# Second layer's attention: a ring of five score banks once the maxima are done, and one pair of banks for the other jobs

## The chip, the cores and the metric

The kernel runs on one core of a Trainium2 chip. Its time is the device time of one execution in microseconds; the median of three timed runs is compared.

## What is computed

Two transformer blocks, each an attention and a mixture of experts with modulated norms and residuals. The change lies in the attention of the second block (x is 2 x 1024 x 128, 16 heads of 8):

```python
q = split_heads(lora_linear(x, wq, aq, bq))
k = split_heads(lora_linear(x, wk, ak, bk))
v = split_heads(lora_linear(x, wv, av, bv))
scores = jnp.einsum('bhqd,bhkd->bhqk', q, k) / jnp.sqrt(jnp.float32(HEAD_DIM))
causal = jnp.tril(jnp.ones((S, S), dtype=bool))
scores = jnp.where(causal, scores, -jnp.inf)
attn = jax.nn.softmax(scores, axis=-1)
ctx = jnp.einsum('bhqk,bhkd->bhqd', attn, v)
```

and then `x = x + ga * lora_linear(ctx, wo, ao, bo)`.

## The kernel before

`attend_narrow` works on 8 groups (2 sequences x 4 groups of 4 heads). For each group it first finds the lowest negated row maxima of the scores (`maxima`: TensorE writes scores with queries as rows, VectorE reduces them), turns them and sends them by DMA into spare rows of Q, so that the second computation of the scores (`scores`, keys as rows) is already shifted. ScalarE takes the exponential of each score (L1538, from `st` to `PT`), GpSimd masks the diagonal blocks (L1341), and TensorE multiplies with the values into one bank `pv` (`products`, L1482).

A step e is one block of 128 keys for one half (512) of the queries and the four heads of a group; a group has 12 steps, 4 for the first half and 8 for the second, and there are 96 steps. A diagonal block has only 512, 384, 256 or 128 columns of queries left. Steps 81 to 95 have the widths 384, 256, 128; 512, 384, 256, 128; 512 five times, 384, 256, 128. The maxima of a group run 16 steps ahead of its exponentials (`OFF`), and `products` two steps behind them (`PV_LAG`). Everything is issued in a fixed order by one loop over u, with e = u - OFF. For TensorE a turn of the loop is: scores of heads 0 and 1, a maximum, score of head 2, any turn or output that is due, products of step e - 2, score of head 3, a maximum, the turn of the lowest maxima. Maxima end at u = 95, so from step 80 on there are none, and from step 81 on no turn of the lowest either.

The eight banks of PSUM are two pairs `mx` (maxima and every turn and output, in alternation: `slot()`), three banks `st` (scores, a ring: score n = 4 e + head goes to bank n modulo 3) and `pv`. `PT` is a ring of three buffers. TensorE waits for the exponential that used a score's bank last:

```python
                n = 4 * e + heads[-1]
                if n >= RINGS:
                    pe.wait_ge(exped, n - RINGS + 1)
```

After the last step of a half ScalarE copies `pv` to `ctx` (L1545, in its order behind the exponentials of two steps later); the next half's first product waits for it. The copied context is turned (L1453), normalised by VectorE (L1618, L1621), and for the last group of a sequence turned again (L1461), copied (L1627), multiplied with the output weights (L1469) and added to x (L1634). These turns fall behind the third score of the steps 87 (for the half that ended with 83), 91 (87's), 93 and 95, and after the last step. A barrier ends the stage.

Of the kernel before, what the change touches and what calls it, by code (L numbers as in the profile page):

```python
# [12 lines left out]
ACT = mybir.ActivationFunctionType  # L13
# [5 lines left out]
P = 128  # L19
# [1175 lines left out]
def attend_narrow(core, c, w):  # L1195
# [8 lines left out]
    GROUPS = B * 4  # L1204
# [5 lines left out]
    N = GROUPS * STEPS  # L1210
    OFF = STEPS + 4
    PV_LAG, TURN, NORM, CTX, OUT = 2, STEPS, 4, 6, 8
    TOTAL = N + OFF + OUT + 1
    RINGS = 3
# [5 lines left out]
    def last_of_half(e):  # L1220

        return 0 <= e < N and e % STEPS in (3, STEPS - 1)

    def halves_before(e):

        return 2 * (e // STEPS) + (e % STEPS > 3)

    def columns(e):

        half, j = E_STEPS[e % STEPS]  # L1230
        first = max(j - HALF * half, 0) * P
        return half, j, first, BANK - first
# [8 lines left out]
    taken_by, jobs_so_far = {}, WARM  # L1241
    for u in range(TOTAL):
        e = u - OFF
        jobs_so_far += u < N
        for name, n, here in (("normed", halves_before(e - NORM), last_of_half(e - NORM)),
                              ("turned", halves_before(e - CTX), last_of_half(e - CTX) and (e - CTX) // STEPS % 4 == 3),
                              ("output", halves_before(e - OUT), last_of_half(e - OUT) and (e - OUT) // STEPS % 4 == 3)):
            if here:
                jobs_so_far += 1
                taken_by[name, n] = jobs_so_far  # L1250
        jobs_so_far += u < N
        if u >= TURN and (u - TURN) % STEPS == 0 and u - TURN < N:
            jobs_so_far += 1
            taken_by["lowest", (u - TURN) // STEPS] = jobs_so_far

    with core.scope() as s:
        split = s.sbuf("split", [P, 2, 2, B * S], F16)
        V = s.sbuf("V", [P, NT, H, 32], F32)
        PT = [s.sbuf(f"PT{i}", [P, 4, BANK], F32) for i in range(RINGS)]
# [8 lines left out]
        mx = [s.psum(f"mx{i}", [P, 2, BANK]) for i in range(2)]  # L1268
        st = [s.psum(f"st{i}", [P, BANK]) for i in range(RINGS)]
# [5 lines left out]
                               "selected", "pv_done", "ctx_read", "inverted"))  # L1275
        rows_in = [[s.sem(f"rows_in{b}{q}") for q in range(2)] for b in range(B)]
        block = s.block()

        PROJ = [(b, half, which) for b in range(B) for half in range(2) for which in (1, 0)]
        MOVES = [(1, half, pair) for half in range(2) for pair in range(2)] + \  # L1280
# [31 lines left out]
        @block.sync  # L1312
        def _(sp):
            sp.wait_ge(lo_done, 4)
            load_rows(sp, 0, 1)
            load_shift(sp, 0)
            sp.wait_ge(lo_done, 8)
            load_rows(sp, 1, 0)
            load_shift(sp, 1)
            load_rows(sp, 1, 1)  # L1320
            for G in range(2, GROUPS):
                load_shift(sp, G)
# [22 lines left out]
        def _(pe):  # L1345
# [30 lines left out]
            jobs = 0  # L1376

            def slot():

                nonlocal jobs  # L1380
                if jobs >= 2:
                    pe.wait_ge(taken, jobs - 1)
                jobs += 1
                return mx[(jobs - 1) % 2]

            for n in range(FIRST_JOBS):
                job(n)
                if n in (5, 7):
                    for pair in range(2):
                        out = slot()  # L1390
                        pe.wait_ge(lo_done, n - 3)
                        move(out[:, 0, :], 0, (n - 5) // 2, pair).then_inc(filled, 1)
# [32 lines left out]
            def scores(e, heads):  # L1425
                G = e // STEPS
                half, j, first, width = columns(e)
                if e % STEPS == 0 and heads[0] == 0:
                    pe.wait_ge(shifted, 16 * SHIFT_DMAS * (G + 1))
                n = 4 * e + heads[-1]  # L1430
                if n >= RINGS:
                    pe.wait_ge(exped, n - RINGS + 1)
                else:
                    pe.wait_ge(lo_done, len(PROJ))
                q0 = half * BANK + first
                k0 = j * P
                for h in heads:
                    rows = slice(ROWS * (h % 2), ROWS * (h % 2 + 1))
                    pair = 2 * G + h // 2
                    pe.matmul(st[(4 * e + h) % RINGS][:, 0:width], w.KT[rows, pair, k0:k0 + P],  # L1440
                              w.QT[rows, pair, q0:q0 + width], start=True, stop=True).then_inc(scored, 1)

            def turn_lowest(G):
                out = slot()
                pe.wait_ge(low_lo, G + 1)
                pe.matmul(out[0:8 * TPB, 0, 0:P], low_parts[G % 2][:].rearrange("p a s t -> p (a s t)"), c.identh[:],
                          start=True, stop=True).then_inc(filled, 1)
# [38 lines left out]
            for u in range(TOTAL):  # L1486
                e = u - OFF
# [23 lines left out]
        @block.scalar  # L1511
        def _(act):
            for n, (kind, k) in enumerate(JOBS):
                act.wait_ge(projected, n + 1)
                src = st[n % RINGS]
                if kind == "project":
                    b, half, which = PROJ[k]
                    t0 = b * S + half * BANK
                    act.copy(split[:, 0, which, t0:t0 + BANK], src[:]).then_inc(hi_done, 1)
                elif kind == "move":  # L1520
                    which, half, pair = MOVES[k]
                    to = (w.QT, w.KT)[which][:, pair, half * BANK:(half + 1) * BANK]
                    if which == 1:
                        act.activation(to, src[:], ACT.Identity, bias=w.big[:]).then_inc(moved, 1)
                    else:
                        act.copy(to, src[:]).then_inc(moved, 1)
                else:
                    act.copy(V[:, 4 * k:4 * k + 4, :, 0:HD1],
                             src[:].rearrange("p (t h d) -> p t h d", t=4, h=H)).then_inc(moved, 1)
            for e in range(N + PV_LAG):  # L1530
                if e < N:
                    half, j, first, width = columns(e)
                    if e >= RINGS:
                        act.wait_ge(pv_done, e - RINGS + 1)
                    for r in range(4):
                        n = 4 * e + r
                        act.wait_ge(scored, n + 1)
                        act.activation(PT[e % RINGS][:, r, 0:width], st[n % RINGS][:, 0:width], ACT.Exp)\  # L1538
                           .then_inc(exped, 1)
                if last_of_half(e - PV_LAG):  # L1540
                    n = halves_before(e - PV_LAG)
                    act.wait_ge(pv_done, e - PV_LAG + 1)
                    if n >= 2:
                        act.wait_ge(taken, taken_by["normed", n - 2])
                    act.copy(ctx[n % 2][:], pv[:]).then_inc(ctx_read, 1)  # L1545

        @block.vector
        def _(dve):
# [13 lines left out]
            jobs = 0  # L1562

            def slot():

                nonlocal jobs
                dve.wait_ge(filled, jobs + 1)
                jobs += 1
                return mx[(jobs - 1) % 2]

            for n in range(WARM):
                half, pair = divmod(n, 2)
                dve.tensor_copy(w.QT[:, pair, half * BANK:(half + 1) * BANK], slot()[:, 0, :]).then_inc(taken, 1)
# [33 lines left out]
            def take_shift(G):  # L1607
                src = slot()
                if G >= 2:
                    dve.wait_ge(shifted, 16 * SHIFT_DMAS * (G - 1))  # L1610
                dve.tensor_copy(shift[G % 2][:], src[0:8 * TPB, 0, 0:P]).then_inc(taken, 1)
# [24 lines left out]
            for u in range(TOTAL):  # L1636
                e = u - OFF
# [421 lines left out]
def block1(core, c, ins, out):  # L2059
    with core.scope() as s:  # L2060
        w = Narrow(s)
        norm_and_weights(core, c, ins, w)
        attend_narrow(core, c, w)
    norm_modulate(core, c, 1, SB, CB)
    with core.scope() as s:
        r = Choice(core, s)
        route_experts_choice(core, c, ins, r, out)
        chosen_experts(core, c, ins, r, out)
# [77 lines left out]
```

## Time and profile before

| | us |
|---|---|
| three timed runs, median (lowest, highest) | 1390.28 (1389.28, 1391.23) |
| the profiled execution's own time | 1388.79 |
| its span | 1387.0 |
| TensorE busy in it | 1118.0 (81%) |
| VectorE | 834.9 (60%) |
| ScalarE | 691.2 (50%) |
| GpSimd | 316.2 (23%) |

The mean granted clock of TensorE is 0.913 of 2.4 GHz. Busy shares are averages over stages of different kinds: a matmul's busy time overlaps its neighbours', and a share says nothing of which wait ends last in one stage. Times in the rows count from the first instruction of the span. In a row of the timeline neighbouring instructions of one line are merged: the start, the time to the last one's end, and their number (x4); in brackets the engine's idle time before and what ended it. PE is TensorE, PEld its weight loads, ACT ScalarE, DVE VectorE, POOL GpSimd, PEq TensorE's sequencer. The shape of a merged row is that of its first instruction.

### The profile page before, as it was taken

The page shows a single profiled execution, that of the slowest core. Times are in us where ns is not written, and L with a number is a line of the kernel's source. Part 1 is how long each engine was busy: PE and PEld are TensorE (multiplying, and loading weights), DVE is VectorE, ACT ScalarE, POOL GpSimd, SP SyncE. Part 2 cuts the span into 40 slices and gives each one's busy share as a digit, 9 for nine tenths or more (in the row PEclk, how much of TensorE's full clock was granted, in tenths as well). Part 3 has the DMA queues.
Part 4 walks back from the last instruction along what each step waited for, and adds up shares of the span by engine and source line. Part 5 has one row for each costly group of instructions (what it writes and reads, how often), then busy time and mean ns, then how long its engine had stood idle before and what let it go on. Part 6 is the DMA issues. An engine that isn't in the chain of part 4 may idle for free. (4 is left out here: it accounts for less than half of the span.)

```text
span 1387.0 us, 26373 instructions
## 1 busy us (share of the span) xinstructions
PE 1118.0 (81%) x8777; PEld 693.2 (50%) x8777; DVE 834.9 (60%) x1720; ACT 691.2 (50%) x1578; POOL 316.2 (23%) x319
## 2 busy tenths in 40 slices
PE   5968999999895999999958799578888888512872
PEld 3435666777443667776645786332223222401552
DVE  6966777777485777777633232697787770362110
ACT  2885666666285666666522112337676676301310
POOL 2860000000384000000014003461111111005675
PEclk9988999999997999999978999799999999555996
DMA  4003223220003032222020894023000000311432
GB/s 144 1 29 94 62 69 104 71 60 0 1 1 101 22 97 88 61 60 60 0 69 31 258 274 124 21 32 51 13 1 2 2 2 1 92 37 25 86 55 23
DMA packets 80129, 80.59 MB, mean 58 GB/s; under 512 B 9856, under 2 KB 63024, under 8 KB 79920
## 3 DMA queue, kind: packets, MB, share of 16 engines
q1 hardware_dynamic: 69936, 71.54, 18.2%
q0 software_dynamic: 6656, 6.43, 2.9%
q10 hardware_dynamic: 3456, 1.57, 0.4%
q8 instruction: 47, 0.77, 0.2%
q14 instruction: 34, 0.28, 0.1%
HBM read 34.22 MB, written 8.47 MB: 31 GB/s over the span
## 5 line engine op out<-in xcount | busy, mean ns | idle before, releaser
L609 DVE TENSOR_REDUCE negmax<-score 128x1 f32<-128x128 f32 (+7 forms) x256 | 193.9, 757 | 135.4 <-PE score L555 133.7
L642 ACT ACTIVATE prob<-score,negmax 128x128 f32<-128x128 f32 (+7 forms) x256 | 191.0, 746 | 67.9 <-DVE negmax L609 65.4
L1538 ACT ACTIVATE PT<-st 128x512 f32<-128x512 f32 (+3 forms) x384 | 164.2, 499 | 72.2 <-PE st L1440 71.1
L552 PE MATMUL score<-Ks,Qs 128*128 128x512 f16 (+3 forms) x768 | 172.9, 335 | 25.2 <-DMA Vs<-V 21.3
L397 POOL TENSOR_TENSOR turned<-by_cos,by_sin 128x256 f32<-128x256 f32 x128 | 112.9, 902 | 305.2 <-DVE by_sin L372 303.0
L582 PE MATMUL ctx_ps<-probT,Vs 128*64 128x128 f32 x2304 | 178.3, 283 | 0.0
L566 PE MATMUL probT_ps<-identf,prob 128*128 128x128 f32 x1152 | 171.3, 276 | 0.0
L1589 DVE TENSOR_REDUCE parts<-mx 128x2 f32<-128x1024 f32 (+3 forms) x160 | 137.4, 899 | 25.1 <-PE mx L1421 24.1
L598 ACT COPY probT<-probT_ps 128x128 f32<-128x128 f32 (+2 forms) x192 | 81.6, 425 | 125.8 <-PE probT_ps L566 125.8
L582 PEld LDWEIGHTS ctx_ps<-probT,Vs 128*64 128x64 f32 x2304 | 120.9, 136 | 39.1 <-issue 37.2
L566 PEld LDWEIGHTS probT_ps<-identf,prob 128*128 128x128 f32 x1152 | 124.1, 142 | 14.5 <-issue 2.1
L598 DVE COPY probT<-probT_ps 128x512 f32<-128x512 f32 (+1 forms) x192 | 118.2, 616 | 3.0 <-PE probT_ps L566 1.3
L333 PE MATMUL proj<-wqkv,h_tile 128*128 128x512 f32 x192 | 98.2, 624 | 19.5 <-ACT V L428 11.1
L1440 PE MATMUL st<-QT,KT 64*128 64x512 f16 (+3 forms) x384 | 93.2, 334 | 15.3 <-ACT PT L1538 12.4
L552 PEld LDWEIGHTS score<-Ks,Qs 128*128 128x128 f16 x768 | 55.1, 99 | 89.8 <-issue 32.6
L1341 POOL TENSOR_SCALAR_AFFINE_SELECT PT<-PT 128x512 f32<-128x512 f32 x64 | 40.6, 634 | 214.5 <-ACT PT L1538 214.5
L1482 PE MATMUL pv<-PT,V 128*32 128x512 f32 (+3 forms) x768 | 83.6, 507 | 2.3 <-ACT ctx L1545 1.7
L1440 PEld LDWEIGHTS st<-QT,KT 64*128 64x128 f16 x384 | 26.7, 94 | 109.1 <-ACT PT L1538 89.1
L245 POOL TENSOR_TENSOR xc<-x,mean 128x1024 f32<-128x1024 f32 x4 | 11.7, 2928 | 294.8 <-DVE mean L257 294.8
L1421 PE MATMUL mx<-KT,QT 64*128 64x512 f16 (+3 forms) x320 | 58.7, 319 | 14.2 <-DVE parts L1584 7.9
L927 PE MATMUL u_ps<-xT,w_up 128*128 128x128 f32 x384 | 50.2, 285 | 10.2 <-DMA w_down<-L_ffn_W 8.5
L555 PE MATMUL score<-causal,identb 128*128 128x128 bf16 x256 | 57.1, 223 | 0.0
(267 smaller groups left out, 1707.8 us busy)
## 6 DMA issues: line engine op xcount, KB each, us to landing
w_up<-L_ffn_W SPq DMA_DIRECT2D x48, 256.0 KB, 3.3
Qs<-Qp SPq DMA_DIRECT2D x16, 512.0 KB, 3.2
Qs<-Qp SPq DMA_DIRECT2D x32, 256.0 KB, 4.8
Ks<-Kp SPq DMA_DIRECT2D x16, 512.0 KB, 5.4
Vs<-V SPq DMA_DIRECT2D x16, 512.0 KB, 5.9
w_down<-L_ffn_W SPq DMA_DIRECT2D x24, 256.0 KB, 3.9
w_up<-L_ffn_w SPq DMA_DIRECT2D x8, 256.0 KB, 3.8
w_down<-L_ffn_w SPq DMA_DIRECT2D x8, 256.0 KB, 4.1
```

What stands on the lines that cost most here:

```text
L333: pe.matmul(proj[(a * CH + ch) % 4][:], h_tile[a][:], wqkv[:, ch * BANK:(ch + 1) * BANK], start=True, stop=True).then_inc(projected, 1)
L397: last = pool.tensor_tensor(turned[g % RING][:, :, half, :], by_cos[g % RING][:, :, half, :], by_sin[g % RING][:, :, 1 - half, :], ALU.add)
L552: pe.matmul(out[:, k0:k1], Qs[a][:, order, h, i * P:(i + 1) * P], Ks[a][:, h if k_heads > 1 else 0, k0:k1], start=(order == 0), stop=(orde ...
L566: last = pe.transpose(probT_ps[m % 2][:, (j % 4) * P:(j % 4 + 1) * P], prob[n % 2][:, j * P:(j + 1) * P], c.identf[:])
L582: last = pe.matmul(ctx_ps[p % 2][h * HW:(h + 1) * HW, 0, :], Vs[a][:, j, h, :], probT[p % 2][:, h, j * P:(j + 1) * P], start=(j == 0), sto ...
L598: copy(probT[p % 2][:, h, k * BANK:k * BANK + w], probT_ps[e][:, 0:w]).then_inc(evac[e], 1)
L609: dve.tensor_reduce(negmax[:, n % 4:n % 4 + 1], score[n % 2][:, 0:width[p]], AX_X, ALU.max, negate=True).then_inc(maxed, 1)
L642: act.activation(prob[n % 2][:, 0:width[p]], score[n % 2][:, 0:width[p]], ACT.Exp, bias=negmax[:, n % 4:n % 4 + 1], accum_out=total[:, p % ...
L1440: pe.matmul(st[(4 * e + h) % RINGS][:, 0:width], w.KT[rows, pair, k0:k0 + P], w.QT[rows, pair, q0:q0 + width], start=True, stop=True).then ...
L1482: last = pe.matmul(pv[32 * r:32 * r + 32, first:BANK], V[:, b * TPB + j, 4 * g + r, :], PT[e % RINGS][:, r, 0:width], start=(j == 0), stop ...
L1538: act.activation(PT[e % RINGS][:, r, 0:width], st[n % RINGS][:, 0:width], ACT.Exp)\
L1589: dve.tensor_reduce(heads[:, :, kind, 1 + part], src[:, :, 0:width], AX_X, ALU.max, negate=True).then_inc(taken, 1)
```

## The change

Three numbers are worked out ahead: ALONE = 4 (N + 1 - OFF) = 324, the first score of step 81; ALONE_JOBS, the number of jobs in the pairs `mx` up to the last turn of the lowest maxima; and SPARE, the pair that the job before this last one used. From score 324 on the scores go through a ring of five banks: the two banks of the pair SPARE and the three of `st`. From job ALONE_JOBS on every job uses the other pair alone and waits until all jobs before it are taken. The waits of the scores follow: score n waits for exponential n - 5. The number of exponentials' buffers, the order of the instructions and the lags stay.

```diff
--- before.py
+++ after.py
@@ -1252,6 +1252,9 @@
         if u >= TURN and (u - TURN) % STEPS == 0 and u - TURN < N:
             jobs_so_far += 1
             taken_by["lowest", (u - TURN) // STEPS] = jobs_so_far
+    ALONE = 4 * (N + 1 - OFF)
+    ALONE_JOBS = taken_by["lowest", GROUPS - 1]
+    SPARE = ALONE_JOBS % 2
 
     with core.scope() as s:
         split = s.sbuf("split", [P, 2, 2, B * S], F16)
@@ -1275,6 +1278,15 @@
                                "selected", "pv_done", "ctx_read", "inverted"))
         rows_in = [[s.sem(f"rows_in{b}{q}") for q in range(2)] for b in range(B)]
         block = s.block()
+        wider = [mx[SPARE][:, 0, :], mx[SPARE][:, 1, :]] + [st[(ALONE + i) % RINGS][:] for i in range(RINGS)]
+
+        def score_bank(n):
+
+            return st[n % RINGS][:] if n < ALONE else wider[(n - ALONE) % len(wider)]
+
+        def job_bank(n):
+
+            return mx[n % 2] if n < ALONE_JOBS else mx[1 - SPARE]
 
         PROJ = [(b, half, which) for b in range(B) for half in range(2) for which in (1, 0)]
         MOVES = [(1, half, pair) for half in range(2) for pair in range(2)] + \
@@ -1378,10 +1390,12 @@
             def slot():
 
                 nonlocal jobs
-                if jobs >= 2:
+                if jobs >= ALONE_JOBS:
+                    pe.wait_ge(taken, jobs)
+                elif jobs >= 2:
                     pe.wait_ge(taken, jobs - 1)
                 jobs += 1
-                return mx[(jobs - 1) % 2]
+                return job_bank(jobs - 1)
 
             for n in range(FIRST_JOBS):
                 job(n)
@@ -1428,7 +1442,12 @@
                 if e % STEPS == 0 and heads[0] == 0:
                     pe.wait_ge(shifted, 16 * SHIFT_DMAS * (G + 1))
                 n = 4 * e + heads[-1]
-                if n >= RINGS:
+                if n >= ALONE + len(wider):
+                    pe.wait_ge(exped, n - len(wider) + 1)
+                elif n >= ALONE:
+                    pe.wait_ge(taken, ALONE_JOBS - 1)
+                    pe.wait_ge(exped, max(n - len(wider), ALONE - RINGS - 1) + 1)
+                elif n >= RINGS:
                     pe.wait_ge(exped, n - RINGS + 1)
                 else:
                     pe.wait_ge(lo_done, len(PROJ))
@@ -1437,7 +1456,7 @@
                 for h in heads:
                     rows = slice(ROWS * (h % 2), ROWS * (h % 2 + 1))
                     pair = 2 * G + h // 2
-                    pe.matmul(st[(4 * e + h) % RINGS][:, 0:width], w.KT[rows, pair, k0:k0 + P],
+                    pe.matmul(score_bank(4 * e + h)[:, 0:width], w.KT[rows, pair, k0:k0 + P],
                               w.QT[rows, pair, q0:q0 + width], start=True, stop=True).then_inc(scored, 1)
 
             def turn_lowest(G):
@@ -1535,7 +1554,7 @@
                     for r in range(4):
                         n = 4 * e + r
                         act.wait_ge(scored, n + 1)
-                        act.activation(PT[e % RINGS][:, r, 0:width], st[n % RINGS][:, 0:width], ACT.Exp)\
+                        act.activation(PT[e % RINGS][:, r, 0:width], score_bank(n)[:, 0:width], ACT.Exp)\
                            .then_inc(exped, 1)
                 if last_of_half(e - PV_LAG):
                     n = halves_before(e - PV_LAG)
@@ -1566,7 +1585,7 @@
                 nonlocal jobs
                 dve.wait_ge(filled, jobs + 1)
                 jobs += 1
-                return mx[(jobs - 1) % 2]
+                return job_bank(jobs - 1)
 
             for n in range(WARM):
                 half, pair = divmod(n, 2)
```

The instructions of TensorE stand in the same order, in other banks. At the start of step 81, right behind the last turn of the lowest maxima (`mx` are the maxima's banks, `st` the scores', `PT` exponentials, `pv` their products with the values `V`; rows of one kind and bank in a row are counted together). Before:

```order
L1440 MATMUL st2_397<-QT_341,KT_342 128x512
L1446 MATMUL mx0_393<-identh_3,low_parts1_384 64x128
L1440 MATMUL st0_395<-QT_341,KT_342 128x384
L1440 MATMUL st1_396<-QT_341,KT_342 128x384
L1440 MATMUL st2_397<-QT_341,KT_342 128x384
L1482 MATMUL pv_398<-PT1_378,V_376 32x512 x4
L1440 MATMUL st0_395<-QT_341,KT_342 128x384
L1440 MATMUL st1_396<-QT_341,KT_342 128x256
L1440 MATMUL st2_397<-QT_341,KT_342 128x256
L1440 MATMUL st0_395<-QT_341,KT_342 128x256
L1482 MATMUL pv_398<-PT2_379,V_376 32x512 x4
```

and now:

```order
L1459 MATMUL st2_397<-QT_341,KT_342 128x512
L1465 MATMUL mx0_393<-identh_3,low_parts1_384 64x128
L1459 MATMUL mx1_394<-QT_341,KT_342 128x384 x2
L1459 MATMUL st0_395<-QT_341,KT_342 128x384
L1501 MATMUL pv_398<-PT1_378,V_376 32x512 x4
L1459 MATMUL st1_396<-QT_341,KT_342 128x384
L1459 MATMUL st2_397<-QT_341,KT_342 128x256
L1459 MATMUL mx1_394<-QT_341,KT_342 128x256 x2
L1501 MATMUL pv_398<-PT2_379,V_376 32x512 x4
```

The first two scores of step 81 went to st1 and st2 after their exponentials of the step before, and the third to st0 behind the fourth of step 80. Now the first two are in mx1 and the third in st0 again, whose last user is exponential 321, the second of step 80.

Around the turn in step 87, before:

```order
L1440 MATMUL st0_395<-QT_341,KT_342 128x256
L1440 MATMUL st1_396<-QT_341,KT_342 128x256
L1482 MATMUL pv_398<-PT0_377,V_376 32x512 x4
L1440 MATMUL st2_397<-QT_341,KT_342 128x256
L1440 MATMUL st0_395<-QT_341,KT_342 128x128
L1440 MATMUL st1_396<-QT_341,KT_342 128x128
L1440 MATMUL st2_397<-QT_341,KT_342 128x128
L1453 MATMUL mx1_394<-identf_2,ctx1_388 128x128 x4
L1482 MATMUL pv_398<-PT1_378,V_376 32x384 x4
L1440 MATMUL st0_395<-QT_341,KT_342 128x128
```

and now:

```order
L1459 MATMUL mx1_394<-QT_341,KT_342 128x256 x2
L1459 MATMUL st0_395<-QT_341,KT_342 128x256
L1501 MATMUL pv_398<-PT0_377,V_376 32x512 x4
L1459 MATMUL st1_396<-QT_341,KT_342 128x256
L1459 MATMUL st2_397<-QT_341,KT_342 128x128
L1459 MATMUL mx1_394<-QT_341,KT_342 128x128 x2
L1472 MATMUL mx0_393<-identf_2,ctx1_388 128x128 x4
L1501 MATMUL pv_398<-PT1_378,V_376 32x384 x4
L1459 MATMUL st0_395<-QT_341,KT_342 128x128
```

Here the turn of the context moved from pair mx1 to mx0, which all later jobs use, and the scores go round five banks; turn, products and scores keep their order.

## Rows read from the trace of the kernel before

**Rows 1.** The page's costliest groups: busy, mean ns; idle before, releaser.
```profile
L1538 ACT ACTIVATE PT<-st 128x512 f32<-128x512 f32 (+3 forms) x384 | 164.2, 499 | 72.2 <-PE st L1440 71.1
...
L1341 POOL TENSOR_SCALAR_AFFINE_SELECT PT<-PT 128x512 f32<-128x512 f32 x64 | 40.6, 634 | 214.5 <-ACT PT L1538 214.5
```

**Rows 2.** Waits, 1141 to 1178 us: total, times, longest.
```profile
PEld st L1440 <- ACT PT L1538: 20.5, 31, 1.7
ACT PT L1538 <- PE st L1440: 11.8, 12, 2.5
```

**Rows 3.** Timeline, full width: start, us, engine, line, op, tiles, shapes, count [idle before].
```profile
1167.46 2.06 ACT L1538 ACTIVATE PT<-st 128x512 f32<-128x512 f32 x4 [2.53 <-PE st L1440]
...
1168.11 0.39 PE L1440 MATMUL st<-QT,KT 64*128 64x512 f16 x1 [0.47 <-ACT PT L1538]
...
1168.43 1.06 PE L1482 MATMUL pv<-PT,V 128*32 128x512 f32 x8
...
1169.43 0.55 PE L1440 MATMUL st<-QT,KT 64*128 64x512 f16 x3
1169.85 1.74 ACT L1538 ACTIVATE PT<-st 128x512 f32<-128x512 f32 x4 [0.33 <-PE st L1440]
```

**Rows 4.** Groups by form, ScalarE, 1141.3 to 1178 us.
```profile
L1538 ACT ACTIVATE PT<-st 128x512 f32<-128x512 f32 x25 | 13.2, 608 | 4.4 <-PE st L1440 4.4
L1538 ACT ACTIVATE PT<-st 128x384 f32<-128x384 f32 x12 | 5.1, 494 | 1.7 <-PE st L1440 1.7
L1538 ACT ACTIVATE PT<-st 128x256 f32<-128x256 f32 x12 | 4.0, 402 | 2.1 <-PE st L1440 2.1
L1538 ACT ACTIVATE PT<-st 128x128 f32<-128x128 f32 x12 | 2.9, 278 | 3.7 <-PE st L1440 3.7
```

**Rows 5.** Timeline, full clock: step 81, P at two widths, turn, output.
```profile
1141.24 1.76 ACT L1538 ACTIVATE PT<-st 128x512 f32<-128x512 f32 x4 [0.33 <-PE st L1440]
...
1141.32 0.34 PE L1440 MATMUL st<-QT,KT 64*128 64x384 f16 x2
...
1142.16 1.06 PE L1482 MATMUL pv<-PT,V 128*32 128x512 f32 x8
...
1146.19 0.85 PE L1482 MATMUL pv<-PT,V 128*32 128x384 f32 x8
...
1146.98 0.44 PE L1440 MATMUL st<-QT,KT 64*128 64x128 f16 x3
...
1170.77 0.66 PE L1461 MATMUL mx<-identf,ctxn 128*128 128x128 f32 x4
...
1175.39 1.16 PE L1469 MATMUL mx<-wo,ctxT 128*128 128x128 f32 x8
```

**Rows 6.** Timeline around the boundary of a half, steps 85 and 86.
```profile
1151.02 0.62 ACT L1545 COPY ctx<-pv 128x512 f32<-128x512 f32 x1
...
1151.79 1.06 PE L1482 MATMUL pv<-PT,V 128*32 128x512 f32 x8 [0.29 <-ACT ctx L1545]
...
1152.78 0.34 PE L1440 MATMUL st<-QT,KT 64*128 64x256 f16 x3
1153.10 0.98 ACT L1538 ACTIVATE PT<-st 128x256 f32<-128x256 f32 x4 [0.62 <-PE st L1440]
```

**Rows 7.** Timeline at the lower clock: P, scores, turn.
```profile
1160.35 1.93 PE L1482 MATMUL pv<-PT,V 128*32 128x512 f32 x8 [0.18 <-ACT ctx L1545]
...
1162.22 1.03 PE L1440 MATMUL st<-QT,KT 64*128 64x512 f16 x3
...
1164.05 1.11 PE L1453 MATMUL mx<-identf,ctx 128*128 128x128 f32 x4
```

**Rows 8.** Window: us, then busy (x) of PE, PEld, DVE, ACT, POOL; PEclk; DMA.
```profile
1160.33:1167.16 6.83, 6.54 (x26) 1.49 (x27) 0.55 (x2) 3.43 (x7) 0.00 (x0) 0.50 0.01 2
```

**Rows 9.** Timeline, last exponential and first instruction of the next stage.
```profile
1177.53 0.28 ACT L1538 ACTIVATE PT<-st 128x128 f32<-128x128 f32 x1 [1.75 <-PE st L1440]
...
1186.32 2.35 DVE L254 TENSOR_REDUCE mean<-x 128x8 f32<-128x1024 f32 x2 [0.33 <-PEq L1256]
```

## The prediction

> **What bounds the kernel now.** The chain that ended last shows only the closing scatter and says nothing of this stage, so I read the costliest groups first: the exponentials of the second layer's attention (L1538) are 164.2 us of ScalarE work, with 72.2 us of idle time before them that scores end [rows 1]. The timeline puts the change's part of that at the end of the stage, after the maxima, from about 1141 to 1178 us. In that stretch the table of waits names a pair of engines that wait for each other: TensorE's score loads for exponentials (20.5 us), ScalarE for scores (11.8 us) [rows 2]. Nothing else can run there: DVE is nearly idle, and the next stage starts only behind a barrier at this stage's end [rows 9]. So what this stretch loses or gains goes into the total one for one, and the 11.8 us of ScalarE's waits are the most that any change of banks can bring.
>
> The timeline shows the loop [rows 3]. Call S0 to S3 the four scores of a step e, X0 to X3 its exponentials, P(e) the eight products of step e. TensorE's order is S0 S1, S2, P(e-2), S3. With three banks S2 of a step waits for X3 of the step before. At 1167.46 four exponentials start, the first is such an X3; S2 can go at 1168.11, P runs from 1168.43, S3 at 1169.43 (in one row with the next step's S0 and S1), and the next X3 at 1169.85. The period is 1169.85 - 1167.46 = 2.39 us: 0.65 for X3 to free its bank, 0.32 for S2, 1.00 for P, 0.42 from S3 to its exponential. Neither engine is full in it: four exponentials at 0.48 us from start to start ((2.06 - 0.61) / 3) are 1.93 us, and TensorE is in use for about 1.5.
>
> **The change, part by part.**
>
> *The ring of five.* From step 81 on, S0 and S1 wait for X0 of the step before, S2 for its X1, S3 for its X2. S2 no longer closes the loop: from X1 of one step, 0.65 + 0.32 + 1.00 + 0.42 = 2.39 us lead to X3 of the next, and ScalarE itself needs 1.93 + 2 x 0.48 = 2.89. So a step of full width is bound by ScalarE at 1.93 us. From start to start I take an exponential's mean duration less 0.13, as at 512 columns: 0.48, 0.37, 0.27 and 0.15 us at 512, 384, 256 and 128 columns [rows 4]. Where steps are narrow, or a turn stands ahead of P, TensorE is the bound. P takes 1.00 us after 512 columns and 0.79 after 384 [rows 5], S0 to S3 together 0.25 to 0.54, since heads on different rows of the array overlap (three scores in 0.55 us [rows 3]). A turn of context adds 0.59, the output 1.09 (the durations less 0.07 of overlap) [rows 5].
>
> From X3 of step 80 at 1141.24 [rows 5], at full clock:
> - Steps 81 to 83, TensorE: S2 goes right behind S0 and S1 (1141.32) instead of waiting for X3, so P starts at 1141.32 + 0.16 + 0.27 = 1141.75, 0.41 earlier than at 1142.16 [rows 5], so S3 of step 81 at 1142.75; then 1.00 + 0.38 and 0.79 + 0.27, and 0.26 to the exponential. X3 of step 83 at 1145.45.
> - Steps 84 and 85, ScalarE, from X3 to X3, the first start-to-start at the step before's width: 0.15 + 3 x 0.48 and 0.48 + 3 x 0.37, near 1.61 each. 1148.67.
> - Step 86, boundary of a half: P must wait until ScalarE has copied the old sums out, and that copy stands behind X3 of step 85. 0.38 to the copy, 0.62 for it, 0.14, P 1.00, 0.31 to the exponential = 2.45, and five banks don't touch it [rows 6]. 1151.12.
> - Step 87, TensorE: turn 0.59 + P 0.79 + scores 0.20. 1152.70.
> - Steps 88 and 89, ScalarE: 1.61 and 1.93. 1156.24.
> - Step 90, the other boundary, at full width: 0.48 + 0.62 + 0.14 + 1.00 + 0.42 = 2.66. 1158.90.
> - Step 91, TensorE: 0.59 + 1.00 + 0.54 = 2.13. Step 92, ScalarE: 1.93. 1162.96.
> - Step 93 with the turn of the normed context: from X1 of step 92, 0.65 + 0.27 + 0.59 + 1.00 + 0.37 = 2.88, less 0.96 = 1.92. 1164.88.
> - Steps 94 and 95, TensorE: 1.33, and 1.09 + 0.79 + 0.22 with the output. X3 of step 95 at 1168.3.
>
> Before, that exponential starts at 1177.53 [rows 9], so the sum is -9.2 us.
>
> *The clock.* Part of this is no gift of the banks. From 1160.33 to 1167.16 the granted clock is 0.50, the lower of the two levels, 1.2 GHz [rows 8]; just before, TensorE had run narrow steps with waits between them. P then takes 1162.22 - 1160.35 = 1.87 us instead of 1.00 [rows 7]. Two P, a turn (1.11 against 0.66 [rows 5, 7]) and the scores (+0.5) make 2.7 us in steps 90 and 91, in a spell of 6.8 us. With five banks the same work stands closer together, but TensorE idles longer in one piece: at both boundaries it has run ahead and waits for the copy, about 1.3 us at step 86 and 1.5 at step 90 (estimates: copy's end less S2's). So I expect a fall near a boundary as often as before. In a step that ScalarE bounds, the half clock costs 0.87 + 0.4 less the slack of 0.4, so 0.9 us; a spell that covers two of them costs 1.9. Ends: 0 (no fall) and 2.7 (as before), or more if it stays down (rival 2). I take 1.9.
>
> The Trainium skill ("TensorE: Matmul & The Clock Gate", section on PSUM-queue depth-cycling) tells of a kernel that cycled through its banks and idled briefly between groups of matmuls, so that its clock swung between both levels. By that rule the swing returns here too, and the sum would be -9.2 + 2.7 = -6.5; if more banks did away with it, -9.2. The trace has the swing once in the 36 us, and no run here shows yet which way it goes.
>
> *The jobs on one pair.* Turns and outputs now use one pair of the maxima's banks and wait until the job before has been taken. There are seven of them in and after the stretch, each many microseconds after the last, and the last three depend on each other's results anyway. Cost 0; if this cover were gone, each would cost one copy of 0.69.
>
> *New waits.* The one on the last job in the maxima's freed pair is met before step 81 begins. The extra wait instructions come four times, below 0.1 us each. The buffers of the exponentials stay three: X0 waits for P(e-3), which stands ahead of S3(e-1) in TensorE's order. The mask on GpSimd needs 0.63 us [rows 1] after X3 and is ready 0.1 to 0.2 us ahead of P at steps 81 and 82, 0.6 at 92; if this thin cover goes, two times 0.2 at most.
>
> *The end.* From the last exponential at 1177.53 to the next stage at 1186.32 [rows 9] the order is one of results alone, with one job after the other: 0, and within 1 us either way by the clock that its turns get.
>
> Sum: -9.2 + 1.9 = -7.3 us. Against the profiled execution, 1388.79, that is 1381.5. The three timed runs lie above it (median 1390.28), so the number that I give is 1390.28 - 7.3 = **1383.0 us**.
>
> **The rivals.**
>
> 1. *The whole sum, at full clock.* For it: denser work. Against it: the two longer idles. -9.2 or, with the timed runs' other swings, up to -10: 1380.3 to 1381.1. Chance 0.17.
>
> 2. *The clock falls at the first boundary and stays down to the end.* Then steps 87 to 95 each pay: seven at 0.6 to 0.9, two near 0.5, about 6.0. -9.2 + 6.0 = -3.2, 1387.1. For it: two longer idles and short narrow steps. Against it: in the trace the level came back after 6.8 us under looser packing than now. Chance 0.10.
>
> 3. *Slower: exponentials out of the maxima's pair are slow while TensorE writes beside them.* Place: two of five exponentials, 24 of 60. The price decides once each takes 9.2 / 24 = 0.38 us more, 0.86 instead of 0.48 from start to start. Taking 0.48 more, they would cost 11.5, so +2.3: 1392.6. Against it: the exponentials read single banks while TensorE writes others now, and take 0.61 in the mean [rows 4]. Chance 0.02.
>
> 4. *It doesn't do what it says:* the same loop through another resource (a buffer of exponentials, TensorE's order). No change, 1390.3. Against it: the row-by-row loop above closes on S2's wait alone. Chance 0.04.
>
> **How the numbers follow.** My forecast has 0.67, rivals 0.17, 0.10, 0.02 and 0.04. The range holds the forecast with its clock terms (0 to 2.7 and somewhat more) and reaches rival 1: 1380.2 to 1386.5. A measurement of this kernel tells about 0.2%, 2.8 us, from no change: faster by more than that are the forecast, rival 1 and most of rival 2, 0.92; within it the rest of rival 2 and rival 4, 0.06; slower 0.02.
>
> **What would show each step right.** ScalarE's waits for scores in the stretch fall from 11.8 us to about 3, those that stay being behind the two copies and at the turns. Steps of full width repeat every 1.93 us; the step from 85 to 86 keeps 2.45. The last exponential lies 27 to 29 us after X3 of step 80 instead of 36.3. The boundary's wait names the copy of the context as TensorE's releaser, over 1 us. A wait of scores for X3 that stays, or exponentials longer than 0.61 us at the new banks, would prove me wrong, and so would a spell at half clock of over 7 us.

## The result and the profile after

The changed kernel takes 1382.43 us (median of 6 runs, 1380.13 to 1385.36) against 1390.37 before on the same chip (6 runs, 1389.28 to 1391.76): a ratio of 0.9944, 95% interval 0.9931 to 0.9958, so 7.9 us less by the medians. Two more sets of runs of the same kernel gave 0.9942 (0.9920 to 0.9963) and 0.9951 (0.9931 to 0.9970). The ratios here and below are not quotients of the medians and can differ from them by about 0.001. Lines of the changed kernel are other ones: L1557 is the exponential, L1459 the scores, L1501 the products, L1564 the copy of the context.

The profiled execution took 1383.82 us against 1388.79, 5.0 less. From X3 of step 80 (1141.24 and 1143.03) to X3 of step 95 its timeline has 30.28 us instead of 36.28 [rows 5, 9], so -6.0; from there to the next stage 7.99 instead of 8.79, so -0.8; ahead of it 1.8 us were lost, nearly all before the stage's first exponential (937.34 before, 939.00 after; from there to X3 of step 80 203.9 and 204.0), where the two programs are the same; and from the next stage on nothing. -6.0 - 0.8 + 1.8 = -5.0. The page of the profile, with the granted clock in 40 slices, shows how little of it is seen from above:

```profile
span 1382.0 us, 26376 instructions
...
PEclk9998999999997999999977999799999999555996
...
L1557 ACT ACTIVATE PT<-st 128x512 f32<-128x512 f32 (+3 forms) x360 | 155.8, 504 | 66.7 <-PE st L1459 63.5
```

The exponential's group has 360 of its 384 instructions, since 24 now read `mx`; its idle time went from 72.2 [rows 1] to 66.7 us.

The table of waits, 1143 to 1174 us (total, times, longest), answers to [rows 2]:

```profile
PEld st L1459 <- ACT PT L1557: 5.6, 9, 1.4
PEld mx L1459 <- ACT PT L1557: 5.1, 9, 0.8
...
ACT PT L1557 <- PE st L1459: 4.0, 4, 1.3
...
PE pv L1501 <- ACT ctx L1564: 2.2, 2, 1.2
ACT PT L1557 <- PE mx L1459: 2.1, 3, 1.6
```

ScalarE's waits for scores fell from 11.8 to 4.0 + 2.1 = 6.1 us. TensorE's waits for exponentials went to the loads for `st` and `mx`, 10.7 us together instead of 20.5, and there is a new wait of 2.2 us, twice over 1 us, for the copy of the context, which took 0.29 and 0.18 us before [rows 6, 7].

The timeline of a full-width stretch at full clock, against [rows 3]:

```profile
1166.06 1.09 ACT L1557 ACTIVATE PT<-st 128x512 f32<-128x512 f32 x2 [1.30 <-PE st L1459]
...
1166.17 1.06 PE L1501 MATMUL pv<-PT,V 128*32 128x512 f32 x8
1167.03 1.10 ACT L1557 ACTIVATE PT<-mx 128x512 f32<-128x512 f32 x2
...
1167.17 0.55 PE L1459 MATMUL st<-QT,KT 64*128 64x512 f16 x3
...
1167.98 1.40 ACT L1557 ACTIVATE PT<-st 128x512 f32<-128x512 f32 x3
```

Behind the first of these exponentials there is no bracket, that is no idle time: X3 of step 91 starts at 1166.06, X3 of step 92 at 1167.98 as the first of the last row, 1.92 us later instead of 2.39. P starts beside them, and S3 with the next two scores at 1167.17 no longer sets anything.

The timeline of the boundary at step 86, against [rows 6]:

```profile
1150.40 0.28 PE L1459 MATMUL st<-QT,KT 64*128 64x256 f16 x1
1150.91 0.67 ACT L1564 COPY ctx<-pv 128x512 f32<-128x512 f32 x1
...
1151.73 1.94 PE L1501 MATMUL pv<-PT,V 128*32 128x512 f32 x8 [1.05 <-ACT ctx L1564]
...
1153.60 0.39 PE L1459 MATMUL st<-QT,KT 64*128 64x256 f16 x2
...
1154.03 0.55 ACT L1557 ACTIVATE PT<-st 128x256 f32<-128x256 f32 x2 [1.60 <-PE mx L1459]
```

TensorE starts the third score at 1150.40 and could go on to P from there. It is idle for 1.05 us until the copy, which stands behind X3 of step 85, has ended; then P runs at half clock, 1.94 us instead of 1.06, and ScalarE has 1.60 us of idle time in its turn. At the second boundary the wait is 1.16 us:

```profile
1160.99 1.12 PE L1501 MATMUL pv<-PT,V 128*32 128x512 f32 x8 [1.16 <-ACT ctx L1564]
```

The windows around both boundaries (us, then busy time of PE, PEld, DVE, ACT, POOL; PEclk; DMA):

```profile
1148.22:1151.63 3.41, 1.95 (x16) 0.56 (x15) 0.00 (x0) 3.41 (x9) 1.13 (x3) 1.00 0.00 0
1151.63:1155.04 3.41, 3.31 (x16) 1.08 (x16) 0.00 (x0) 1.69 (x7) 0.74 (x2) 0.50 0.00 0
1158.46:1161.87 3.41, 1.74 (x12) 0.38 (x11) 0.00 (x0) 3.41 (x8) 0.00 (x0) 1.00 0.00 0
1161.87:1165.28 3.41, 3.41 (x20) 1.06 (x16) 0.55 (x2) 2.52 (x5) 0.00 (x0) 0.50 0.03 5
```

Each spell at 0.50, the lower level of 1.2 GHz, comes behind a stretch in which TensorE waited for a copy: it was busy for 1.95 and 1.74 of 3.41 us there. The first spell begins 0.1 us before its wait ends (1151.63 and 1151.73), the second 0.9 us behind the end of its wait (1161.87 and 1160.99).

Exponentials out of the maxima's banks are no slower than others (groups by form, 1141.3 to 1170 us):

```profile
L1557 ACT ACTIVATE PT<-st 128x512 f32<-128x512 f32 x19 | 10.6, 621 | 2.0 <-PE st L1459 1.6 <-PE mx L1459 0.4
L1557 ACT ACTIVATE PT<-mx 128x512 f32<-128x512 f32 x9 | 5.3, 627 | 0.0
```

And the end, against [rows 9]:

```profile
1173.31 0.28 ACT L1557 ACTIVATE PT<-st 128x128 f32<-128x128 f32 x1 [1.19 <-PE st L1459]
...
1181.30 1.22 DVE L254 TENSOR_REDUCE mean<-x 128x8 f32<-128x1024 f32 x1 [0.33 <-PEq L1259]
```

### The profile page after: what moved, and what is told of

It is laid out like the page before. It is cut to its first block and busy times, and to the rows that moved or that the text cites. A ratio compares the mean times of both kernels' runs of the same rounds, so it can differ in the third digit from the quotient of the medians.

```text
span 1382.0 us, 26376 instructions
## 1 busy us (share of the span) xinstructions
PE 1117.5 (81%) x8777; PEld 694.1 (50%) x8777; DVE 835.0 (60%) x1720; ACT 690.0 (50%) x1578; POOL 316.1 (23%) x319
## 5 line engine op out<-in xcount | busy, mean ns | idle before, releaser
L1557 ACT ACTIVATE PT<-st 128x512 f32<-128x512 f32 (+3 forms) x360 | 155.8, 504 | 66.7 <-PE st L1459 63.5
L1459 PE MATMUL st<-QT,KT 64*128 64x512 f16 (+3 forms) x360 | 87.8, 334 | 9.7 <-ACT PT L1557 6.9
L1501 PE MATMUL pv<-PT,V 128*32 128x512 f32 (+3 forms) x768 | 83.3, 506 | 4.1 <-ACT ctx L1564 3.5
L245 POOL TENSOR_TENSOR xc<-x,mean 128x1024 f32<-128x1024 f32 x4 | 11.7, 2928 | 294.9 <-DVE mean L257 294.9
L1459 PEld LDWEIGHTS st<-QT,KT 64*128 64x128 f16 x360 | 25.3, 94 | 94.9 <-ACT PT L1557 74.2
L927 PE MATMUL u_ps<-xT,w_up 128*128 128x128 f32 x384 | 50.4, 286 | 10.7 <-DMA w_down<-L_ffn_W 9.2
```

Of the source, the lines that this page charges most:

```text
L1459: pe.matmul(score_bank(4 * e + h)[:, 0:width], w.KT[rows, pair, k0:k0 + P], w.QT[rows, pair, q0:q0 + width], start=True, stop=True).then_i ...
L1501: last = pe.matmul(pv[32 * r:32 * r + 32, first:BANK], V[:, b * TPB + j, 4 * g + r, :], PT[e % RINGS][:, r, 0:width], start=(j == 0), stop ...
L1557: act.activation(PT[e % RINGS][:, r, 0:width], score_bank(n)[:, 0:width], ACT.Exp)\
```

## Experiments

All kernels are edits of the changed one. "Stretch" is the time from X3 of step 80 to X3 of step 95 in the profiled execution. It is exact to a few hundredths from profile to profile where the clock is the same, while medians on one chip spread by several us, so both are given.

| kernel | median us | before beside it | ratio, interval | stretch | of it at half clock |
|---|---|---|---|---|---|
| before | 1390.37 | | | 36.28 | 6.83 |
| change | 1382.43 | 1390.37 | 0.9944, 0.9931-0.9958 | 30.28 | 6.83 |
| e1 change again | 1383.40 | 1389.85 | 0.9942, 0.9920-0.9963 | 30.28 | 6.83 |
| e2 four banks | 1382.53 | 1389.85 | 0.9936, 0.9915-0.9958 | 29.80 | 3.41 |
| e3 early copy | 1378.98 | 1389.85 | 0.9912, 0.9889-0.9935 | 26.32 | 0 |
| e4 nine filler matmuls | 1382.10 | 1389.85 | 0.9935, 0.9915-0.9955 | 29.32 | 0 |
| e5 four filler matmuls | 1379.26 | 1390.94 | 0.9922, 0.9900-0.9943 | 27.26 | 0 |
| e6 VectorE's copy | 1377.88 | 1390.94 | 0.9911, 0.9890-0.9932 | 25.34 | 0 |
| e7 early copy, three banks | 1391.45 | 1390.94 | 1.0010, 0.9986-1.0035 | 40.38 | 20.48 |
| e8 jobs on one pair alone | 1391.15 | 1390.94 | 0.9999, 0.9982-1.0017 | 39.76 | 20.48 |
| e9 change again | 1384.18 | 1390.22 | 0.9951, 0.9931-0.9970 | 30.28 | 6.83 |
| e10 VectorE's copy again | 1374.71 | 1390.22 | 0.9894, 0.9875-0.9912 | 25.34 | 0 |
| e11 early copy everywhere | 1383.14 | 1390.22 | 0.9945, 0.9928-0.9961 | 26.32 | 0 |

**The change again (e1, e9).** No edit.

> The changed kernel once more, for the spread and for a second profile. My reading of the first profile of it: X3 of step 80 to X3 of step 95 took 30.28 us against 36.28 before and 27.1 worked out at full clock; the 3.2 us over are two spells at half clock, one behind each wait for the copied context. Theory 'clock': this profile's stretch is 27 to 31 us and what it has over 27.1 goes with its time at half clock between X3 of step 80 and X3 of step 95 (about 0.45 us for each us of half clock); median 0.9944 of before again. Rival 'my sum forgot a wait': near 30 whatever the clock does.

> The changed kernel on the same chip as the next two. By the clock theory its stretch from X3 of step 80 to X3 of step 95 is 27.2 us plus about 0.45 us for each us of it at half clock; by the count of chips so far it is 0.994 of before.

In all three profiles the stretch is 30.28 us, with two spells of 3.41 us, the first 8.6 us behind X3 of step 80 and the second 18.8 to 18.9. The 3.1 us over about 27.2 (the sum gave 27.1, e5 measured 27.26) in 6.83 us of half clock are 0.45 for each. Since the three profiles agree, they can't show what happens without a spell; e5 does.

**Four banks (e2).**

```diff
-        wider = [mx[SPARE][:, 0, :], mx[SPARE][:, 1, :]] + [st[(ALONE + i) % RINGS][:] for i in range(RINGS)]
+        wider = [mx[SPARE][:, 0, :]] + [st[(ALONE + i) % RINGS][:] for i in range(RINGS)]
```

> A ring of four banks instead of five (one bank of the maxima's pair less). Theory 'only the wait of S2 for X3 closed the loop': with four, S2 waits for X2 of the step before, 0.65 + 0.32 + 1.00 + 0.42 = 2.39 us lead from it to the next X3 and ScalarE needs 1.93 + 0.48 = 2.41, so full-width steps still take 1.93 to 2.0; narrow steps and turns lose a little. Nearly the whole gain stays: -6.5 to -8 us against before. Rival 'each bank gives its share': half of the gain, about -4 us.

Full-width steps took 1.91 and 1.92 us as with five. The step with a turn (93) took 2.42 instead of 1.93, step 95 2.35 instead of 2.09, step 82 1.47 instead of 1.32. In step 93, by the timeline (start, us):

```profile
1163.08 0.59 ACT L1557 ACTIVATE PT<-mx 128x512 f32<-128x512 f32 x1
1163.55 1.59 ACT L1557 ACTIVATE PT<-st 128x512 f32<-128x512 f32 x3
...
1164.97 0.66 PE L1480 MATMUL mx<-identf,ctxn 128*128 128x128 f32 x4
...
1165.56 1.06 PE L1501 MATMUL pv<-PT,V 128*32 128x512 f32 x8
...
1166.92 0.49 ACT L1557 ACTIVATE PT<-st 128x384 f32<-128x384 f32 x1 [0.63 <-PE st L1459]
```

TensorE's third score waits for X2 now, not X1, so the turn (L1480) starts 0.46 us behind X3 of step 92 (the last of the row at 1163.55, at 1164.51), where the change has it 0.03 ahead (1167.95 and 1167.98); P and X3 of step 93 follow, the latter after 0.63 us of idle time. At full clock the stretch would be 28.4 us (29.80 less 1.4 for the one spell), so four banks bring 5.2 of the 6.4 us that five bring (33.6, 28.4, 27.2). These are estimates: 33.6 is the 36.28 of before less the 2.7 that the prediction put down to its spell. The fourth bank carries the change, as the loop through S2's wait had it.

The waits for the copy are shorter here, 0.67 us at both boundaries (P at 1149.68 and at 1158.87), and only the first was followed by a spell:

```profile
1149.68 1.93 PE L1501 MATMUL pv<-PT,V 128*32 128x512 f32 x8 [0.67 <-ACT ctx L1564]
```

So the length of the wait alone doesn't decide whether the clock falls.

**Filler in the two waits (e4, e5).** Nine, then four matmuls of 128 columns into a bank that nobody reads, ahead of the products of steps 84 and 88. They add work; the outputs are computed as before.

```diff
+                if e - PV_LAG in (84, 88):
+                    for _ in range(4):
+                        pe.matmul(mx[1 - SPARE][:, 1, 0:P], c.identf[:], c.identf[:], start=True, stop=True)
```

> The changed kernel with nine extra matmuls of 128 columns (about 1.0 us in all at full clock, into a bank that nobody reads) ahead of P at the two boundaries, where TensorE waits for the copy. Nothing else changes; P may be up to 0.2 us late. Theory 'these waits bring the granted clock down': no spell at 0.50 between X3 of step 80 and X3 of step 95, the stretch takes 27 to 27.6 us, the median is 1 to 3 us under the changed kernel's and its spread smaller. Rival 'the clock falls anyway or its cost is hidden': no gain, or 0.4 us slower.

> The filler with four matmuls instead of nine. The trace of the nine showed that each is carried out as two of 0.12 us, 2.27 us in all, and that P was 1.1 and 1.0 us late for it at the two boundaries; no spell at half clock came. Four fit into the wait of about 1.1 us. Theory 'the two waits bring the clock down': no spell between X3 of step 80 and X3 of step 95, that stretch 27.1 to 27.6 us, median 2 us under the nine's 1382.1, so near 1380, with a spread below 2 us. Rival 'the filler itself costs what the clock gives': the stretch over 28.5 us or a spell at half clock in it.

The nine were twice as long as I had costed them (x18 in the timeline), so that P was late:

```profile
1149.98 2.27 PE L1523 MATMUL mx<-identf 128*128 128x128 f32 x18
1150.29 0.67 ACT L1567 COPY ctx<-pv 128x512 f32<-128x512 f32 x1
...
1152.19 1.06 PE L1501 MATMUL pv<-PT,V 128*32 128x512 f32 x8
```

The copy was done at 1150.96, P could start only at 1152.19. Still there was no spell. The stretch, 29.32 us, missed the 27 to 27.6 that I had expected, and up to the next stage e4 takes as long as the change (38.1 and 38.3 us from X3 of step 80). The four fit, and the whole stretch ran at full clock:

```profile
1141.20:1168.46 27.26, 26.17 (x221) 9.37 (x225) 2.77 (x7) 24.19 (x62) 6.98 (x11) 1.00 0.01 2
```

27.26 us against 30.28: the same banks, the same waits, only the clock differs. That is the price of the two spells, 3.0 us, and 27.26 is the number that the sum at full clock had foretold as 27.1. The median was 1379.26, 11.7 under before on its chip. The spread is another matter: the nine kept all runs within 1.2 us (e1 beside them 8.4), the four had 1374.59 to 1380.97, where I had expected under 2. What moves the timed runs besides these two spells stays open.

**The copy earlier, and on another engine (e3, e6, e10).** In e3 ScalarE copies behind X1 instead of X3, from step 81 on:

```diff
...
+                        if r == 1 and 4 * e >= ALONE:
+                            copy_context(e)
-                if last_of_half(e - PV_LAG):
...
+                if e >= N or 4 * e < ALONE:
+                    copy_context(e)
```

> From step 81 on ScalarE copies the old sums out behind X1 instead of X3 of the step, at both boundaries. Theory 'the boundary's wait for the copy is what is left, and it brings the half clock on': P of step 84 starts about 0.8 us and P of step 88 about 1.0 us earlier; TensorE's waits for the context fall from 2.2 us to under 0.5; with fewer and shorter spells at half clock the kernel gains 1.5 to 4 us on the changed one, near 1379.5. Rival 'the copy is only moved, ScalarE is the bound': within 0.5 us of the changed kernel.

```profile
1151.28 0.65 ACT L1556 COPY ctx<-pv 128x512 f32<-128x512 f32 x1
...
1151.74 0.96 ACT L1566 ACTIVATE PT<-st 128x384 f32<-128x384 f32 x2
...
1152.07 1.07 PE L1501 MATMUL pv<-PT,V 128*32 128x512 f32 x8 [0.29 <-ACT ctx L1556]
```

P of step 84 runs 7.93 us after X3 of step 80 instead of 8.70. Steps 86 and 90 take 1.26 and 1.91 us (3.48 and 2.99 in the change), steps 85 and 89 0.47 more for the copy, no spell, stretch 26.32. In e6 VectorE copies:

```diff
-                if last_of_half(e - PV_LAG):
+                if last_of_half(e - PV_LAG) and 4 * e < ALONE:
...
+                if last_of_half(e - PV_LAG) and 4 * e >= ALONE:
+                    n = halves_before(e - PV_LAG)
+                    dve.wait_ge(pv_done, e - PV_LAG + 1)
+                    dve.wait_ge(taken, taken_by["normed", n - 2])
+                    dve.tensor_copy(ctx[n % 2][:], pv[:]).then_inc(ctx_read, 1)
```

> From step 81 on VectorE, idle there, copies the sums out as soon as they are done, ScalarE no longer. Theory 'ScalarE and the place of the copy are what binds at the boundaries': the two boundary steps lose 0.47 us of ScalarE each on top of the early copy; stretch from X3 of step 80 to X3 of step 95 25.4 to 26.0 us against 26.32 with ScalarE's early copy; the last copy is slower by 0.1. About 0.5 to 1 us under the early copy's 1379.0. Rival 'TensorE is the bound there': same as the early copy within 0.3.

> VectorE's copy again, beside the change. The stretch is 25.3 us at full clock (25.34 in its first profile), so 1.9 us under the change's 27.2 and more where the change falls to half clock: 3 to 5 us under the change. If its lead came from the first chip's state alone, under 1.5 us.

```profile
1150.06 0.69 DVE L1663 COPY ctx<-pv 128x512 f32<-128x512 f32 x1 [5.91 <-PE pv L1501]
...
1151.05 0.28 PE L1459 MATMUL st<-QT,KT 64*128 64x256 f16 x1
...
1151.26 1.06 PE L1501 MATMUL pv<-PT,V 128*32 128x512 f32 x8
```

The copy is over before TensorE's third score, so nothing waits for it any more. The stretch is 25.34 us in both profiles, 1.0 under e3, all of it at full clock:

```profile
1143.68:1169.02 25.34, 24.28 (x205) 7.68 (x209) 4.15 (x9) 23.02 (x61) 6.98 (x11) 1.00 0.01 2
```

This version beats before and the change: 0.9894 of before beside a change at 0.9951, 1374.7 against 1384.2 on the same chip. Of these 9.5 us the stretch explains 4.9. The profiled pair (1378.60 and 1385.43) differs by 6.8: 4.9 in the stretch, 2.2 in the later stages and 0.2 ahead, where the programs are the same, less 0.5 between the stretch and the next stage. The rest of the medians' difference the runs don't explain.

Over e3, ScalarE's early copy, VectorE's has no lead that is shown. Its stretch is 1.0 us shorter, but from X3 of step 95 to the next stage e6 and e10 take 8.90 and 8.44 us and e3 7.42, with a mean granted clock of 0.71 and 0.79 in e6 and e10 and 1.00 in e3. From X3 of step 80 to the next stage that is 34.2 and 33.8 against 33.7 us, and the ratios of e6 and e3 are 0.9911 and 0.9912.

**Three banks (e7, e8).** Both take `score_bank` and its waits back to the ring of three; e7 has e3's early copy as well.

> Only the jobs on one pair after the maxima, scores in the three old banks. Predicted cost 0: the steps as before, every turn at the same place, within 1 us of before. Rival 'a turn waits for the job before it': a wait of turns for VectorE appears and the median rises by 0.7 us or more.

> The early copy with the three old score banks (the five-bank ring undone, the jobs on one pair kept). Theory 'the copy binds only once the ring doesn't': at the boundaries the loop through S2's wait sets 2.1 to 2.4 us, so only about 0.3 us each is gained at full clock; stretch 32.5 to 35 us, median within 0.5 to 2.5 us under before (some of it by the clock). Rival 'the early copy is worth its 4 us by itself': 4 us under before.

Jobs on one pair cost nothing: ratio 0.9999, and the steps at full clock (81 to 85, 92 to 95) are those of before to 0.02 us. The turns' waits for VectorE are those of before too, 0.8 and 0.9 us behind the stretch. The early copy with three banks is worth nothing either: 1.0010, where 0.5 to 2.5 us under before were expected, and a stretch of 40.38 us, where 32.5 to 35 were. Against e8, which has the same spell, steps 85 and 89 take 0.55 and 0.47 us more for the copy, and steps 86 and 90 give back only 0.26 and 0.03. What the early copy does in steps 86 and 90 at full clock can't be seen, because both profiles show something that the one of before didn't. The windows of e8:

```profile
1143.18:1152.69 9.51, 7.61 (x61) 1.97 (x61) 0.28 (x1) 7.57 (x21) 3.17 (x5) 1.00 0.01 2
1152.69:1173.17 20.48, 19.07 (x82) 4.32 (x82) 1.10 (x4) 11.56 (x28) 1.90 (x3) 0.50 0.00 1
1173.17:1182.94 9.77, 8.09 (x63) 3.00 (x66) 1.38 (x2) 5.82 (x17) 1.90 (x3) 1.00 0.00 1
```

A spell of 20.48 us at half clock, steps 86 to 91. With three banks the clock can stay down for three times as long as in the profile of before; why it came back sooner there the runs don't show. And the wait for the copy doesn't bring this spell on: it is 0.17 us in e8, and the clock falls before it. If before falls into such a spell too, its stretch lies between 36.3 and 39.8 us; its single profile doesn't show that. Its 23 timed runs on that chip lay between 1384.65 and 1399.33; of the six slowest five had a mean granted clock of 0.906 to 0.908, all others 0.910 to 0.914. So long times go with a low clock, but the runs don't say in which stage. With five banks no spell in the stretch was longer than 3.41 us in nine profiles.

**The early copy everywhere (e11).**

> The early copy by ScalarE at every half of the stage, not from step 81 on alone (12 more copies earlier). There the maxima are interleaved and the three banks remain. Theory 'the copy binds only where the ring doesn't': within 1 us of the early copy from step 81 on, X3 of step 80 about 204.0 us after the first exponential as in all kernels so far. Rival 'each boundary costs': 13 boundaries at 0.5 to 1 us each, 6 us and more to be had.

Neither holds. The last stretch is e3's, 26.32, but the steps 0 to 80 took 206.65 us instead of 204.0. TensorE's waits for exponentials, 935 to 1142 us, in the change and in e11:

```profile
PEld st L1459 <- ACT PT L1557: 67.7, 127, 0.8
```

```profile
PEld st L1459 <- ACT PT L1566: 77.4, 144, 1.3
```

Among the maxima, with three banks, the copy between X1 and X2 delays the exponential for which the ring waits. So an early copy pays where ScalarE's order has slack behind it, and costs where it stands in the loop; that the three banks are the reason is argued from this table, and was not tried apart.

## Why the prediction was right

**The loop and its period.** Right. S2's wait for X3 closed it; without it full-width steps take 1.92 us (forecast 1.93). The eleven steps that ran at full clock came within 0.06 us of the working: 81 1.87 (1.88), 84 and 85 together 3.26 (3.22), 92 1.92 (1.93), 93 1.93 (1.92), 94 1.32 (1.33), 95 2.09 (2.10). The sum at full clock, 27.1, came within 0.2 of e5's 27.26, where P of step 84 starts 8.70 us behind X3 of step 80, as in the change.

**The boundaries.** Right that five banks don't touch them: 2.50 and 2.71 us in e5 (forecast 2.45 and 2.66; the copy takes 0.67 instead of 0.62), and that TensorE would wait there for the copy for over 1 us (1.05 and 1.16; the estimates were 1.3 and 1.5).

**The clock.** Right in kind, mis-sized. The step that failed is "a spell that covers two of them costs 1.9": I had one spell, over steps that ScalarE bounds, each with a slack of 0.4 us. There are two, one behind each wait for the copy, and both fall on steps that TensorE bounds: 86 and 87 (3.48 and 2.09 instead of 2.45 and 1.58), 90 and 91 (2.99 and 3.37 instead of 2.66 and 2.13). That is 3.1 us instead of 1.9. The upper end given, 2.7, was short too. (Two steps at 0.9 are 1.8 and not 1.9, a slip of 0.1.) The rule of the Trainium skill ("TensorE: Matmul & The Clock Gate", on depth-cycling), that idles between groups of matmuls make the clock swing, agrees with the trace here: two spells, behind idles of 1.05 and 1.16 us. With five banks what brings it on is the wait for the copy and not the ring, since e3, e5 and e6 have the ring and no swing in the stretch. With three banks spells come although that wait is short (0.18 us before, 0.17 in e8), and what brings those on is open.

**Why -7.9 and not -6.** The profiled pair differs by 6.0 in the stretch, less than forecast; the medians by 7.9, more. The parts of the profiled pair's 5.0 are -6.0, -0.8 behind the stretch and +1.8 ahead of it, of which I had put the second at 0, within 1 us, and the third not at all. That before may lose up to 3.5 us more to its clock (39.76 in e8 against 36.28) was no term either, and it would work for the change; by how much long spells move before's median the runs don't tell. So the stretch, which I had worked out, gave 1.3 us less than I forecast, and that the median of 1382.43 still lies 0.6 us from my 1383.0 is in part luck.

**The zero terms.** Jobs on one pair: 0 in e8, step by step at full clock, and within 2.5 us by its medians' interval. The end chain: -0.8 in the profile, within the 1 us given, by its clock: it takes 7.42 us in e2 and e3, which have none of it at 0.50, 7.99 in the change with 2.4 us at 0.50, and 8.79 before with 5.5. ScalarE's waits fell to 6.1 and not to "about 3": of the 3.1 over, 1.6 is the wait behind P at half clock in step 86 alone.

**The rivals.** The whole sum at full clock did not come by itself but with e5. The clock staying down to the end did not come with five banks; with three it stayed down for 20.48 us in two profiles. Slow exponentials out of `mx`: 0.627 against 0.621 us, no. Both are longer than the 0.61 that I had named as a sign of being wrong, but they are so from either kind of bank, and full-width steps still repeat every 1.92 us. That it doesn't do what it says: no.

## What to carry to other kernels

Follow a producer's and a consumer's ring back to the one wait that closes the loop, and write down its period at each number of banks: here, by estimate at full clock, the fourth bank brought 5.2 us and the fifth 1.2. When a loop is opened, the next wait in the same place is the next bound, and it can cost more than its length, since TensorE's clock fell behind both of these waits. Then move such a wait's work to an earlier place or to an engine that is idle in that stretch. The order matters: with five banks the earlier copy took the stretch from 30.28 to 26.32 us, with three it brought nothing (e7). VectorE's copy with three banks was not tried.

## What the runs showed of the hardware

The price of a short idle of TensorE: with waits of 1.05 and 1.16 us came 3.41 us at 1.2 GHz each, and together they cost 3.0 us of the stretch's 30.3. The length of the idle isn't all: in e2 two waits of 0.67 us were followed by one spell. Four added matmuls in each of the two gaps, about 1.0 us, took both spells away. And the length of a spell varies: with three banks TensorE's clock stayed at 0.50 for 20.48 us in e7 and e8, where the profile of before has 6.83. Whether the slower steps themselves keep the clock down was not tried.
